# Three-layer SAGE and three-layer graph convolution: new stage order inside a step of the third SAGE layer

### Which function is being tuned?

```python
def sage(x, Wl, bl, Wr):
    ssum = segment_sum(x[src], dst)
    mean = ssum / clip(deg, 1.0)[:, None]
    return mean @ Wl + bl + x @ Wr

def graph_conv(h, W, b):
    m = (h @ W)[src] * norm_src[:, None]
    return segment_sum(m, dst) * norm_dst[:, None] + b

h = relu(layernorm(x))
h = relu(sage(h, Wl1, bl1, Wr1)); h = relu(sage(h, Wl2, bl2, Wr2))
x = x + sage(h, Wl3, bl3, Wr3)            # SAGE3: with the residual
h = relu(layernorm(x))                    # and the layer norm behind it
h = relu(graph_conv(h, W1, b1)); h = relu(graph_conv(h, W2, b2))
return x + graph_conv(h, W3, b3)
```

### Which lines change?

Only the order of stages in a step of the third SAGE pass is changed, and one offset. On VectorE the two ring adds, with the place load, the margin and the one-hots, now stand first; the product's sum and the residual follow; the reciprocal, scale and shift stand last. On ScalarE the square root stands first instead of last, and the copies of the transposed rows work 14 instead of 15 blocks ahead (with the index copy at 15 instead of 16). The general path, for inputs whose edges do not fit the slots, gets the square root first too. No instruction is added or removed.

```diff
 # ScalarE, layer()
                 if ph == SAGE3:
-                    stages = [(15, rows_out_t), (16, stage_idx), (7, l_prod_out), (0, l_finish), (4, l_deviation)]
+                    stages = [(4, l_deviation), (14, rows_out_t), (15, stage_idx), (7, l_prod_out), (0, l_finish)]
 # ScalarE, general_layer()
                 if ph == SAGE3:
-                    stages = [(9, rows_out_t), (7, g_prod_out), (0, g_finish), (4, g_deviation)]
+                    stages = [(4, g_deviation), (9, rows_out_t), (7, g_prod_out), (0, g_finish)]
 # VectorE, layer()
                 if ph == SAGE3:
-                    stages = [(0, l_invert), (1, l_differ), (7, load_starts), (6, fold_margin), (3, l_combine), (0, l_scale), (1, l_square),
-                              (2, l_residual), (0, l_shift), (1, l_add(0)), (7, add_first), (1, l_add(1)), (9, onehots), (7, add_second),
-                              (2, l_statistics)]
+                    stages = [(7, load_starts), (6, fold_margin), (7, add_first), (1, l_differ), (9, onehots), (1, l_square), (7, add_second),
+                              (1, l_add(0)), (3, l_combine), (1, l_add(1)), (2, l_residual), (0, l_invert), (2, l_statistics), (0, l_scale),
+                              (0, l_shift)]
```

### What did one profiled run look like?

The page is one execution under the profiler, slowest core; times in us unless marked ns, Lnnn a source line. Parts: engine busy times, 40 slices in busy tenths (PEclk is TensorE's granted clock), DMA queues, the critical chain, the costliest instruction groups (busy, mean ns, idle before and its releaser), DMA issues.

```text
span 4865.7 us, 131352 instructions
## 1 busy us (share of the span) xinstructions
PE 3937.0 (81%) x25907; PEld 3169.7 (65%) x25907; DVE 3923.6 (81%) x11005; ACT 3366.1 (69%) x9803; POOL 2503.5 (51%) x2380
## 2 busy tenths in 40 slices
PE   0056668999979999957777888879998999988888
PEld 0011117999979999946565666667776777766666
DVE  6999997888888888847767777767886787878888
ACT  0056668999968998846666666667776777766666
POOL 2000005666646666534333434357776777777775
PEclk9965558999989999989999999989999999999999
DMA  2056666666646666556767677678887888789998
GB/s 62 0 166 221 213 218 187 201 199 202 202 140 202 200 199 202 184 160 213 215 213 218 210 219 218 210 229 247 250 252 218 249 253 249 238 283 314 311 313 281
DMA packets 594774, 1041.48 MB, mean 214 GB/s; under 512 B 127956, under 2 KB 129684, under 8 KB 594699
## 3 DMA queue, kind: packets, MB, share of 16 engines
q1 hardware_dynamic: 518283, 883.84, 55.5%
q0 software_dynamic: 76416, 156.83, 13.3%
HBM read 628.11 MB, written 412.67 MB: 214 GB/s over the span
## 4 chain that ended last, share of the span: by engine, by line
DVE 24%; issue 22%; PE 20%; ACT 14%; DMA 7%; DVEq 5%; POOL 3%; ACTq 2%; SPq 1%; POOLq 0%
PE bank L1540 8%; DVE ring L1294 5%; ACT part L675 5%; DMA slot_rows<-h_b,idx_four 4%; PE bank L1547 4%; DVE bn L1166 3%; POOL slot_rows L625 3%; DMA slot_rows<-h_a,idx_four 3%; DVE onehot L1254 2%; PE bank L1572 2%; ACT result L694 2%; DVE xt_sb L1032 2%; ACT ring L736 2%; ACT result L699 2%; ACT xt_sb L735 2%
## 5 line engine op out<-in xcount | busy, mean ns | idle before, releaser
L625 POOL DMA_INDIRECT slot_rows<-h_a,idx_four x1176 | 1234.3, 1050 | 1727.6 <-issue 1128.6
L625 POOL DMA_INDIRECT slot_rows<-h_b,idx_four x1176 | 1244.4, 1058 | 585.2 <-issue 513.0
L1294 DVE TENSOR_TENSOR ring<-ring,bank 128x368 f32 x2352 | 1251.6, 532 | 157.1 <-DVE ring L1294 78.4
L1254 DVE TENSOR_SCALAR onehot<-cst,slot_place 128x368 fp32r<-128x368 f32 x2352 | 890.5, 420 | 7.3 <-issue 4.2
L1572 PE MATMUL bank<-cst,x_rows 128*128 128x128 f32 x4704 | 720.5, 277 | 90.2 <-DMA x_rows<-h_a 48.7
L675 ACT ACTIVATE part<-bank,inv_deg 128x128 f32<-128x128 f32 x2352 | 675.4, 375 | 137.9 <-PE bank L1547 133.3
L1554 PE MATMUL bank<-onehot,slot_hi 128*128 128x368 f32 x1960 | 739.9, 377 | 20.3 <-issue 7.1
L736 ACT COPY ring<-bank 128x512 f32<-128x512 f32 x1176 | 713.6, 607 | 21.7 <-PE bank L1572 21.7
L1540 PEld LDWEIGHTS bank<-w_l,ring 128*128 128x128 f32 x4704 | 627.5, 198 | 108.6 <-issue 73.0
L1540 PE MATMUL bank<-w_g,ring 128*128 128x128 f32 x4704 | 684.0, 289 | 0.0
L1540 PE MATMUL bank<-w_l,ring 128*128 128x128 f32 x4704 | 649.0, 283 | 32.5 <-issue 21.7
(11 more groups left out here) (172 smaller groups left out, 4647.4 us busy)
## 6 DMA issues: line engine op xcount, KB each, us to landing
h_a<-result SPq DMA_DIRECT2D x588, 256.0 KB
x_rows<-h_a SPq DMA_DIRECT2D x588, 256.0 KB
h_b<-result SPq DMA_DIRECT2D x588, 256.0 KB
x_rows<-h_b SPq DMA_DIRECT2D x588, 256.0 KB
res_rows<-x SPq DMA_DIRECT2D x198, 256.0 KB
res_rows<-residual SPq DMA_DIRECT2D x196, 256.0 KB
out<-result SPq DMA_DIRECT2D x195, 256.0 KB
keys<-x SPq DMA_DIRECT2D x192, 256.0 KB, 3.5
```

The costliest lines, as they stand in the source:

```text
L625: pool.indirect_dma_start(slot_rows[k][:, j, :], None, H_IN[ph][:, :], bass.IndirectOffsetOnAxis(ap=idx_four[r // UN][:, k * PAIR + j:k * ...
L1254: last_op = dve.tensor_scalar(onehot[k][:, j, :], place_iota, slot_place[:, bass.ds(b * PAIR + j, 1)], None, ALU.is_equal)
L1294: return dve.tensor_tensor(at, at, slot_banks(ph, k)[j][:, 0:WIN].rearrange("d (i p) -> d i p", i=RPP), ALU.add)
```

### How long did it take before?

| what | value |
|---|---|
| time, median of 3 | 4877.14 us (4863.67 to 4879.93) |
| profiled execution: its time | 4867.57 us |
| profiled execution: its span | 4865.7 us |
| TensorE matmul busy | 3937.0 us (81%) |
| VectorE busy | 3923.6 us (81%) |
| ScalarE busy | 3366.1 us (69%) |
| GpSimd busy | 2503.5 us (51%) |
| mean granted TensorE clock | 0.927 of full speed |

### What did the forecast say?

The prediction took VectorE's chain to bound the third SAGE pass: 98 us (reciprocal) and 79 us (scaled rows) made at most 177 us, less 20% for new waits 140 us, giving 4737 us, range 4685 to 4810 us.

### Did it help?

The kernel now needs 1.7% less time.

The changed kernel takes 4787.87 us (median of 4 executions, 4785.33 to 4791.74) against 4874.96 us (4863.67 to 4879.93): a ratio of 0.9825, 95% interval 0.9806 to 0.9844, or 87 us less. The profiled execution took 4785.33 us. Forecast were 4737 us and a range of 4685 to 4810 us: the direction holds and the time lies in the range, but 87 us came where 140 us were expected. The range reached 73 us above the 4737 us, and that room, not the sum, holds the result.

A forecast was written before the change was run, and what follows sets the result against it.

The forecast's parts named there:

- VectorE's chain bounds the pass: Third SAGE pass: VectorE's 4.0 us a block of work and issue exceeds ScalarE's or TensorE's own; its waits set the time.
- the reciprocal's wait for the square root: VectorE's step, third SAGE pass: 45.5 us idle per 91 blocks goes with square root first and reciprocal late, 98 us.
- the wait for the scaled rows: VectorE's product sum waiting for ScalarE's rows: 37 us, worth 79 us over the pass, goes as ring adds fill the time.
- 177 us called available: Third SAGE pass: the most that the removed VectorE waits could give; 140 us of it was expected.
- the stop once in a turn: VectorE, third pass loop: about 4.6 us, taken for the register load of ring places; 12 turns make 55 us, which stay.
- The 20%, 35 us, that was set aside for new waits: Share of the 177 us expected back as new VectorE waits, at ring adds for transposed copies and for TensorE's sums.
- The rival that was feared: Copies one block later end after VectorE's first ring add: 231 us lost against 98 won, about 5010 us; slower 0.07.

### Why 87 us and not 140: the waits went as forecast, and the register load took more back

The main cause. VectorE bounds the third SAGE pass. The change took nearly all its waits on ScalarE away, 150 us over the pass (other waits of a turn of eight blocks: 7.68 to 1.14 us, 23 turns), and lost 64 us of it again where VectorE stands still once in a turn for the load of 16 places into its registers (4.53 to 7.32 us). The pass went from 1043 to 959 us, the kernel from 4875 to 4788 us. With every offset of VectorE's list larger by one, which moves the load's address in the table to a multiple of 64 bytes, the kernel after took 4675 us with a stop of 2.56 us; larger by two, with the address 8 bytes past such a multiple, it took 4774 us with a stop of 6.82 us. So what the load takes can be had back. With the address moved to a multiple of 64 in the kernel before too (4803 us), the change is worth 128 us.

Point by point:

- That VectorE's chain bounds the pass and the change only moves its waits: right. VectorE's working time of a turn went from 31.31 to 31.67 us, and the pass shortened with its idle time. That no other engine stood right behind it is shown by the kernel after with the short load: the turn fell from 40.13 to 35.44 us, by the 4.7 us that the stop shrank.
- That the reciprocal's wait for the square root (98 us) and the wait for the scaled rows (79 us) can be had: right in what is there. Of 177 us called available (7.68 x 23 by the turns), 150 went. The profile of after has neither wait on VectorE from 2200 to 2700 us.
- That these are two gains, one for each half of the change: not so. ScalarE's half alone (square root first, copies one block later) took 4771.8 us and VectorE's half alone (ring adds first, reciprocal last) 4767.6 us, against 4871 us: each gains as much time as both. For the reciprocal, either the square root comes earlier or its result is asked for later; one is enough. VectorE's half removes the waits for the scaled rows too (other waits 0.99 us a turn). ScalarE's half does not: they were still waited for, 43.5 us in 800 us, and it came out level because the stop at the load was shorter, 5.64 against 7.32 us.
- The step that failed: the stop once in a turn was taken to be a constant 4.6 us that stays. It was 4.53 us before, but 7.32 us after: 64 us over the pass came back at the very term that was held constant. The 20%, 35 us, that was set aside for new waits was about right in size: all other waits left are 1.14 x 23 = 26 us, of which those for TensorE's sums were 9.8 us in 800 us; none for the transposed copies was found that is not a stop at the load. That the time still lay in the range is owed to the range's width.
- Of the 2.79 us by which the stop grew, the order of VectorE's list explains 1.5 us. Before, the load began while the statistics of the last block were still running, for 0.93 us more, and the first instruction behind it, the product's sum, started 0.23 us after its end: in every turn but the first the stop was 0.70 us shorter than the load. After, the scale and shift, which wait for each other, stand in front of the load, which starts 0.36 us after them, and the ring add behind it needs four sequencer instructions and starts 0.47 us after its end: in every turn but the first the stop is 0.83 us longer than the load. With ScalarE's half alone, so in the old order, the stop is again 0.70 us shorter; with VectorE's half alone it is 0.83 us longer. In the kernel after with every offset of VectorE's list larger by two, the load again begins while the statistics run, and the stop is only 0.13 us longer than the load. The profile after shows both ends: the load starts at 2337.85 us, behind a shift at 2337.32 us, ends at 2344.52 us, and the add starts at 2344.99 us.
- The other 1.3 us is the load itself, 5.26 to 6.53 us in the mean, and its cause stays open. ScalarE's half alone has it too (6.36 us), so VectorE's order is not needed for it. Traffic does not settle it. The DMA engines were busier while the loads ran after than before (0.90 against 0.84, means over 21 loads), but with VectorE's half alone the share was 0.95 and the load shorter than after, 6.03 us. In the kernel before with the load at a multiple of 64 bytes, the mean share was 0.96 in eight loads of 1.10 us and 0.94 in twelve of 2.0 to 2.5 us.
- The 128 us with both addresses moved are not the change without the load. In that kernel before, VectorE waited at the load for ScalarE's scaled rows, about 2.7 us whether the load took 1.10 or 2.49 us. The load alone would have stopped it for about 1.77 - 0.70 = 1.1 us, an estimate from the other turns in that order, against 2.56 us after. So about 1.5 x 23 = 34 us were lost at the load there too.
- TensorE's mean granted clock in the pass was 0.95 of full speed before and 0.90 after (2160 to 2960 us). That cannot have cost much on VectorE's path: its waits for TensorE's sums were 9.8 us in these 800 us.
- The rival that was feared, that each step would wait for the copies made one block later (5010 us), did not come: VectorE's only waits put down to a copy from 2200 to 2700 us, four with 28.5 us, are stops at the load with another name. One such, 7.40 us in front of the ring add at 2304.60 us, is filled in the chain by the load that starts at 2297.57 us and takes 6.56 us.

The square root at the head of ScalarE's step made a new wait, for VectorE's variance (39.0 us in 500 us, 25 times). It costs nothing visible, since ScalarE is not the bound: in the kernel after with the load at a multiple of 64 bytes it grew to 122.6 us in 800 us, and that kernel was the fastest, with 4675 us.

### What carries over to other kernels?

When one engine bounds a stage and its list is reordered, count the waits per turn of the loop and also look at what each fixed stop has in front and behind it: a stop that used to overlap with work can be fully exposed by the new order, and no wait in the list shows it but "issue". A result that is needed late and a producer that is moved early are two cures for one wait; try each alone before taking both. And where "issue" or a releaser long done comes with a constant length once in a turn, look at the sequencer's own instructions in the chain of waits.

### What did the runs show of the hardware?

A load of 16 consecutive 4-byte values into VectorE's registers took 1.10 us in the median where it began 32 bytes past a multiple of 64 in the table (second SAGE pass, both kernels), 2.1 to 2.8 us in the third pass at a multiple of 64, and 5.2 to 6.8 us in that pass at 56 or 8 bytes past one. By the kernel after, that is 6.53 us / 16 = 0.41 us a value against 2.44 / 16 = 0.15 us. Moving the address to a multiple of 64, with every offset of VectorE's list larger by one, took 113 us off the 4788 us; by an estimate, 16 of these (0.70 us in each of 23 turns) are owed to the scale and shift, which then no longer stood in front of the load. The loads of four values ahead of the loop agree: 0.97 us at 8, 24 or 40 bytes in the kernels before and after, 0.34 to 0.35 us at 16, 32 or 48 bytes in the kernel before with offsets larger by one. Of the loads named here, the short ones began at a multiple of 16 bytes and the long ones did not; which multiple counts, and why, was not tested. Nor was it found why, at a multiple of 64 in the third pass, some loads took 1.10 us, as in the second pass, and most about twice as long.

The Trainium skill, page "Runtime: NRT & Kernel Launch", section "Instruction fetch mechanics", puts a register load, of the kind that the runtime inserts, at about 200 ns a register, even in bulk. The loads here are the kernel's own, from a table in SBUF. The trace agrees only in order of size where the address is off (0.33 us a value before, 0.41 after); at the better address of the second pass it is 1.10 / 16 = 0.07 us, and there the measurement decides. The same section warns that a taken branch can cost an instruction fetch; here the stop starts right behind the loop's branch (line 343, 0.10 us of sequencer time), but it shrank when the load's address was moved to a multiple of 64 bytes and came back at 8 bytes past one, so it was the load.
